# An embedding and interaction tower on eight cores: other packet sizes for one broadcast load, another place for late weights and transposes

## The diff under test

The load of x0 is cut by field group: one DMA for each of the ten groups, over all 128 partitions, in descriptors of 2 KB (before: 12 DMAs of 32 partitions, in descriptors of 4, 6 and 10 KB); they are issued in the order of the pairs. SyncE waits for chunk 1's gathers before it issues layer 2's whole weights and the top layers' small ones. The gathers are counted in four groups rather than three, and ScalarE repeats chunk 1's left rows in two steps, behind the second and behind the third pair. GpSimd takes the copies of chunk 1 ahead of the split of layer 2's weights. Pair 3, which is summed whole, goes from the fourth place to the last but one, so chunk 1's left transposes stand behind the third and its right ones behind the fourth pair (before: the fifth). The low parts of the first six pairs come four pairs later instead of two, and layer 0's outputs of chunk 1 are taken behind pair 8 rather than from pair 7 on.

```diff
-PIECES = ((0, 2), (2, 5), (5, 10))
-GROUPS = ((0, 2), (2, 9), (9, 10))
+PIECES = ((0, 1), (1, 2), (2, 3), (3, 5), (5, 7), (7, 10))
+GROUPS = ((0, 2), (2, 7), (7, 9), (9, 10))
+FIRST_LOW_BEHIND = 4
@@ ORDER
-    (0, "L1"): ((0, None), (1, None), (2, "pool"), (3, None), (4, "pool"), (5, "pool"),
-                (6, "pool"), (7, "tile"), (8, "pool"), (9, "pool")),
+    (0, "L1"): ((0, None), (1, None), (2, "pool"), (4, "pool"), (5, "pool"), (6, "pool"),
+                (7, "tile"), (8, "pool"), (3, None), (9, "pool")),
+SPREAD_ORDER = [g for g, _ in ORDER[0, "L1"]]
+def low_behind(n):
+    return FIRST_LOW_BEHIND if n < CUT else LOW_BEHIND
@@ sums_in_order
-        if n >= LOW_BEHIND and way(ITEMS[n - LOW_BEHIND]):
-            out.append((ITEMS[n - LOW_BEHIND], "low"))
+        out += [(ITEMS[m], "low") for m in range(n + 1) if m + low_behind(m) == n and way(ITEMS[m])]
@@
-LEFT_ROWS_AFTER = (0, "L1", 1)
+LEFT_ROWS_AFTER = {(0, "L1", 1): range(0, 2), (0, "L1", 2): range(2, len(GROUPS))}
 LEFT_AFTER = (0, "L1", 2)
 RIGHT_AFTER = (0, "L1", 4)
-OUTPUTS_AFTER = {(0, "L1", 7): ((1, "L0"), (0, 1, 2)), (0, "L1", 8): ((1, "L0"), (3, 4, 5)),
-                 (0, "L1", 9): ((1, "L0"), (6,))}
+OUTPUTS_AFTER = {(0, "L1", 8): ((1, "L0"), (0, 1, 2, 3, 4, 5)), (0, "L1", 9): ((1, "L0"), (6,))}
@@ sync: load_spread(c, p)
-                at, end = PIECES[p]
-                for q in range(FPT):
-                    row = x0_dram[c, GAT * q + at:GAT * q + at + 1, 0:1]
-                    sp.dma_start(spread[q * QUAD:(q + 1) * QUAD, c, at:end, :].rearrange("p g n -> p (g n)"),
-                                 bass.AP(row.tensor, row.offset, [[0, QUAD], [1, (end - at) * N]])
+                for g in SPREAD_ORDER[slice(*PIECES[p])]:
+                    row = x0_dram[c, g:g + 1, 0:1]
+                    sp.dma_start(spread[:, c, g, :],
+                                 bass.AP(row.tensor, row.offset, [[GAT * N, FPT], [0, QUAD], [1, N]])
                                  ).then_inc(spread_in[c][p], 16)
@@ sync, behind chunk 0's load_spread
+            for n, (at, end) in enumerate(GROUPS):
+                sp.wait_ge(gathered[1][n], 16 * (end - at))
             sp.dma_start(w_sb["L2"][:, :, :], w2).then_inc(whole_in, 16)
             sp.dma_start(wt1c_sb[:, :], wt1c).then_inc(top_in, 16)
@@ gpsimd
-            pool.wait_ge(high_w_ready, 2)
-            pool.tensor_tensor(low_w["L2"]..., to_split["L2"], high_w["L2"]..., ALU.subtract)
             for n, (at, end) in enumerate(GROUPS):
                 pool.wait_ge(gathered[1][n], 16 * (end - at))
             pool.tensor_copy(gat[:, 1, GAT:2 * GAT, :], gat[:, 1, 0:GAT, :]).then_inc(twice_ready, 1)
             pool.wait_ge(twice_ready, len(GROUPS) + 1)
             pool.wait_ge(right_done[0], HALVES)
             pool.tensor_copy(shifted("right"), shifts_of(1)).then_inc(right_rows_ready, 1)
+            pool.wait_ge(high_w_ready, 2)
+            pool.tensor_tensor(low_w["L2"]..., to_split["L2"], high_w["L2"]..., ALU.subtract)
@@ scalar, in the loop over ITEMS
-                if item == LEFT_ROWS_AFTER:
+                if item in LEFT_ROWS_AFTER:
                     act.wait_ge(left_done[0], LEFT_COPIES)
-                    for n in range(len(GROUPS)):
+                    for n in LEFT_ROWS_AFTER[item]:
                         repeat_left(1, n)
```

More of the change, by code:

```diff
@@ L111, in sums_in_order @@
         out.append((x, "main"))
-        if n >= LOW_BEHIND and way(ITEMS[n - LOW_BEHIND]):
-            out.append((ITEMS[n - LOW_BEHIND], "low"))
-    return out + [(x, "low") for x in ITEMS[-LOW_BEHIND:] if way(x)]
+        out += [(ITEMS[m], "low") for m in range(n + 1) if m + low_behind(m) == n and way(ITEMS[m])]
+    return out + [(x, "low") for m, x in enumerate(ITEMS) if m + low_behind(m) >= len(ITEMS) and way(x)]
 SUMS = sums_in_order()
@@ L381, in _ @@
                 gather(1, j)
-            pool.wait_ge(high_w_ready, 2)
-            pool.tensor_tensor(low_w["L2"][:, :, :].rearrange("p t s -> p (t s)"), to_split["L2"],
-                               high_w["L2"][:, :, :].rearrange("p t s -> p (t s)").bitcast(F32),
-                               ALU.subtract).then_inc(low_w_ready, 1)
+            pool.wait_ge(blank_ready, 3)
             for n, (at, end) in enumerate(GROUPS):
@@ L395, in _ @@
             pool.tensor_copy(shifted("right"), shifts_of(1)).then_inc(right_rows_ready, 1)
+            pool.wait_ge(high_w_ready, 2)
+            pool.tensor_tensor(low_w["L2"][:, :, :].rearrange("p t s -> p (t s)"), to_split["L2"],
+                               high_w["L2"][:, :, :].rearrange("p t s -> p (t s)").bitcast(F32),
+                               ALU.subtract).then_inc(low_w_ready, 1)
             for item in ITEMS:
@@ L553, in first_product @@
                 slot = RING_AT[item] % RING
-                dve.wait_ge(spread_in[0][0], 16 * FPT)
+                dve.wait_ge(spread_in[0][0], 16)
                 dve.wait_ge(first_x, PARTS - 1 + 2)
@@ L566, in product @@
                 if item == FIRST_OF[1, "L1"]:
[L567 to L571, removed]
+                    for p, (at, end) in enumerate(PIECES):
+                        dve.wait_ge(spread_in[1][p], 16 * (end - at))
+                for p, (at, end) in enumerate(PIECES):
+                    if item == (0, "L1", SPREAD_ORDER[at]):
+                        dve.wait_ge(spread_in[0][p], 16 * (end - at))
                 if way(item) == "tile":
```

## The program it belongs to

```python
e = stack([tbl_f[ids[:, f]] for f in range(39)], axis=1)      # 512 x 39 x 16
x0 = xk = e
for W, b in ((w0, b0), (w1, b1), (w2, b2)):                   # layers 0, 1, 2
    z = relu(einsum('bhd,bkd,hks->bsd', x0, xk, W) + b[None, :, None])
    xk = z[:, :64, :]                                          # next layer's input
    direct.append(z[:, 64:, :])                                # the last layer: all of z
z = sum(concatenate(direct, axis=1), axis=-1)
h = relu(concatenate([z, dense_ctx], axis=1) @ W_top1 + b_top1)
y = relu(h @ W_top2 + b_top2) @ W_top3
```

## The kernel as it stood

| | before |
|---|---|
| time, median of 3 runs | 129.21 us (127.93 to 130.04) |
| the profiled execution: time, span of its slowest core | 128.81 us, 126.6 us |
| spans of the 8 cores | 122.2 to 126.6 us |
| busy: PE, DVE, POOL, ACT | 100.6, 79.5, 78.0, 63.1 us |
| mean granted TensorE clock of the slowest core | 0.946 |
| DMA moved | 10.67 MB in 4053 packets |

### One profiled run, no edit

One profiled execution on the slowest core, in us unless ns is written; L12 is line 12 of the kernel. 1 busy time (PEld: TensorE's weight loads), 2 busy tenths in 40 slices (PEclk: granted clock), 3 DMA queues, 4 the chain that ended last, 5 costly groups with the idle time before them and its releaser, 6 DMA issues.

```text
span 126.6 us, 1094 instructions; the slowest of 8 cores (122.2 to 126.6 us)
## 1 busy us (share of the span) xinstructions
PE 100.6 (79%) x374; PEld 67.4 (53%) x374; DVE 79.5 (63%) x83; ACT 63.1 (50%) x82; POOL 78.0 (62%) x49
## 2 busy tenths in 40 slices
PE   0039759994840299999955999999999999999992
PEld 0014159982210285955533677666676876766660
DVE  1000094995790025199955898999989899993301
ACT  4001544768500707100899969886998936330200
POOL 1878770578891941930538997789768999910000
PEclk9999977999999559999999999999999999999959
DMA  2797048269997001399997000000000000000000
GB/s 33 248 303 206 6 80 258 29 136 226 254 204 178 6 5 26 51 203 232 220 203 254 3 0 0 5 0 0 0 0 0 0 0 0 0 5 0 0 0 0
DMA packets 4053, 10.67 MB, mean 84 GB/s; under 512 B 1226, under 2 KB 2219, under 8 KB 3644
## 3 DMA queue, kind: packets, MB, share of 16 engines
q1 hardware_dynamic: 3408, 10.45, 33.6%
q0 software_dynamic: 640, 0.16, 1.8%
HBM read 10.44 MB, written 0.16 MB: 84 GB/s over the span
## 4 chain that ended last, share of the span: by engine, by line
PE 60%; POOL 12%; DMA 10%; ACT 9%; issue 6%; DVE 1%; DVEq 0%
PE psum L699 20%; PE psum L689 18%; POOL gat L358 12%; PE psum L707 10%; DMA gat<-table_dram,index 9%; PE psum L662 5%; PE psum L669 3%; ACT high L425 3%; ACT left_rows L410 2%; PE psum L781 2%; ACT psum L462 2%; PE psum L712 2%; DMA ids_sb<-ids_dram 1%; DVE logit L599 1%; ACT left L452 1%
## 5 line engine op out<-in xcount | busy, mean ns | idle before, releaser
L366 POOL TENSOR_TENSOR low<-prod,high 128x1024 fp32r<-128x1024 f32 x21 | 50.0, 2399 | 17.8 <-ACT high L425 17.7
L582 DVE TENSOR_TENSOR prod<-spread,psum 128x1024 f32<-128x1024 f32 x31 | 36.7, 1214 | 2.9 <-ACT psum L462 2.9
L699 PE MATMUL psum<-high,high_w_L 128*128 128x512 f32 x58 | 24.9, 429 | 10.1 <-ACT high L425 10.1
L689 PE MATMUL psum<-prod,w_sb 128*128 128x512 f32 x60 | 28.5, 598 | 2.4 <-DVE prod L556 1.9
L425 ACT ACTIVATE high<-prod 128x1024 fp32r<-128x1024 f32 x21 | 21.9, 1054 | 12.2 <-DVE prod L582 11.8
L358 POOL DMA_INDIRECT gat<-table_dram,index x20 | 20.9, 1046 | 10.3 <-issue 5.5
L699 PE MATMUL psum<-high,low_w_L 128*128 128x512 f32 x58 | 23.3, 402 | 0.0
L707 PE MATMUL psum<-low,high_w_L 128*128 128x512 f32 x58 | 21.6, 453 | 0.0
L699 PEld LDWEIGHTS psum<-high,high_w_L 128*128 128x128 f32 x58 | 11.1, 192 | 16.2 <-issue 9.2
L689 PEld LDWEIGHTS psum<-prod,w_sb 128*128 128x128 f32 x60 | 10.9, 189 | 13.0 <-issue 9.8
L536 DVE TENSOR_TENSOR prod<-left,psum 128x512 f32<-128x512 f32 (+3 forms) x15 | 12.2, 860 | 5.2 <-PE psum L669 5.1
(11 more groups left out here) (46 smaller groups left out, 82.6 us busy)
## 6 DMA issues: line engine op xcount, KB each, us to landing
spread<-x_rows SPq DMA_DIRECT2D x8, 320.0 KB, 8.4
spread<-x_rows SPq DMA_DIRECT2D x8, 192.0 KB, 5.2
spread<-w_split_dram SPq DMA_DIRECT2D x1, 1024.0 KB, 5.9
spread<-x_rows SPq DMA_DIRECT2D x8, 128.0 KB, 3.6
spread<-w_split_dram SPq DMA_DIRECT2D x1, 896.0 KB
w_sb<-w_dram SPq DMA_DIRECT2D x2, 384.0 KB
w_sb<-w0a_dram SPq DMA_DIRECT2D x1, 512.0 KB, 5.0
spread<-w0b_dram SPq DMA_DIRECT2D x1, 512.0 KB, 6.3
```

Of the source, the lines that this page charges most:

```text
L366: pool.tensor_tensor(low[:, h, :, :], prod[:, RING_AT[item] % RING, :, :], high[:, h, :, :].bitcast(F32), ALU.subtract).then_inc(pool_low, 1)
L582: dve.tensor_tensor(to, spread[:, c, g, :].unsqueeze(1).to_broadcast([P, 2, N]), x[c][:, :, :], ALU.mult).then_inc(prod_done, 1)
L689: last = pe.matmul(z[c], w_sb[kind][:, at + t, :], prod[:, RING_AT[item] % RING, t, :], start=starts and t == 0, stop=ends and t == 1)
L699: pe.matmul(z[c], v[kind][:, at + t, :], high[:, h, t, :], start=starts and t == 0 and v is high_w, stop=False)
```

## Timing with the edit

Change in run time: +18.4%.

The kernel after the change takes 152.74 us (152.3 to 153.11, 4 runs), against 129.5 us of the kernel before in the same comparison: ratio 1.184, interval 1.172 to 1.196. It is slower by 23 us, where 7 us less was forecast.

The account below looks back on a forecast made before the run. The prediction took chunk 1's gathers to bound the kernel where the change acts. Earlier gathers, transposes and layer 0 summed to about 7.5 us, counted as 7 for ScalarE's copies and late lows: 122.0 us, between 118.5 and 126.0.

Parts of the forecast that it names:

- the losing case: Chunk 1's pairs and gathers: 2 KB packets halve x0's load rate, filling queues beyond 45 us; about 131 us, chance 0.04.
- What bounds the kernel before: Chunk 1's gathers, behind x0's load and late weights: the last one that counts landed 9.09 us after issue; ScalarE waits.
- Small packets let the gathers in: Chunk 1's gathers: their 64-byte packets pass between 2 KB packets; last gather lands near 36 to 37 us, not 41.
- the sum: Ahead of chunk 1's gathers: 0.5 MB taken out, at 230 GB/s, is 2.2 us; all gains sum to about 7.5 us.
- The gain of the new order: Chunk 1: right transposes end 8 us earlier, layer 1 starts near 62 instead of 69.51 us; 7 us counted in all.
- The stage behind: From chunk 1's layer 1 on: TensorE nearly saturated with the same work, so the gain of 7 us reaches the end.

## Afterwards

### Why the prediction was wrong

The forecast was 122 us, a gain of 7 us, on the argument that chunk 1's gathers, stuck behind x0's load and the late weights, set the pace. What happened is a loss of 23 us (152.74 against 129.5 us).

**The main cause.** The new load of x0 puts the 4 quadrants in the slowest dimension of its source (the first, stepped last), and such a DMA used a quarter of the DMA engines: while chunk 1's x0 came in, the DMA share was 26% at 101 GB/s, where the old form (slowest dimension 32), with some of the top weights beside it, had all 16 busy at 243 GB/s. From its first issue to its landing the load took 32 us (59.67 to 91.96), against at most 15 us before (51.7 to 66.6), and VectorE, ScalarE and TensorE stood for it one behind the other for 27 to 31 us. It was also issued 8 us later than before, as SyncE was still held by chunk 0's load when chunk 1's x0 was ready to be stored. The new load alone, put into the kernel before, took 152.75 us, as long as the whole change with 152.74. The same form with packets of 4 to 10 KB kept the loss (ratio 1.186, share 25%), and truly 2 KB packets with 32 slowest had none (ratio 0.975, share 95%). So it is the pattern and not the packet size. That the count of 4 in it is the cause is read from the share of a quarter: the new form also has its repeats in the middle and writes 128 partitions in one DMA instead of 32, and no run changed one of these by itself. The top weights, written to 128 partitions with 128 rows slowest, moved at 228 GB/s between 65.5 and 70 us of the kernel before, so 128 partitions alone are not slow. Nor does a view here name the engines one by one.

The Trainium skill states this rule, in "DMA: Bandwidth & Descriptors", section "Why a DMA increments its semaphore by 16 and not by 1": the number of engines is the largest count up to 16 that divides the slowest dimensions of both sides. With 4 on the source and 128 on the destination that gives 4, and the measured shares of 25 to 26% agree; with 32 on both sides, as in the old form, it gives 16, and shares of 95% and more agree. The Trainium skill's same page, section "Rules for kernel authors", names an outermost dimension below 16 as what confines a DMA.

**The step that failed** is the unspoken one that x0's load keeps its rate. It fell from 243 to 101 GB/s, and chunk 1's first product of layer 1, which waits for it, came at 92.2 us instead of 67.8. The prediction did name a slow load as the way to lose, at 131 us, but hung it on packets of 2 KB, and dismissed it by the top weights, read as 203 to 254 GB/s in rows of 1 and 2 KB. The slice with 203 was mostly x0's own old load (0.93 MB of the top weights' 1 MB moved behind 66 us), and the weights have 128 rows as their slowest dimension, so they were evidence on packet size and none on this pattern. Even the losing case was too small: it let the load fill the queue in chunk 0 and hold the gathers back, which in fact came in earlier, and left out that chunk 1's load stands on the path ahead of every product of the next stage. On all eight cores its store was issued 6.4 to 7.1 us after x0 was ready, behind chunk 0's slow load and the late weights, and the load followed the store 7.3 us later instead of 2.4 (presumably since the queue was still full; with the new load alone in the kernel before it was 7.6, but the queue was not tried by itself).

**What bounds the kernel before** (chunk 1's gathers, through ScalarE's wait): right as far as the chain shows. ScalarE waited 7.5 us for them on the slowest core. After the change they came in at 38.3 us instead of 41.2 on the slowest core, and the slow load did that: with it alone in the kernel before they came in at 37.0 us in the median of the cores, against 37.4 with the whole change and 41.0 before. That three quarters of the DMA engines were left free for them is the likely reason.

**Small packets let the gathers in**: wrong as to the end of the wait. Expected was the last gather at 36 to 37 us. With packets of truly 2 KB on all engines it was in at 41.0 us (median of the cores), as before; only the first seven of ten groups came earlier. With large packets and the new order it was 39.0 and 39.9 us in two profiles, 1 to 2 us earlier, against the 2.2 us that the sum gave the late weights' new place. Of the whole change only that place alters the traffic ahead of the gathers, but it was not tried by itself. On the slowest cores nothing came earlier: 41.3 and 41.5 us, against 41.2 before.

**The gain of the new order**: the right sign, mis-sized. With the load's old form the order gave 126.43 us against 129.66 us (ratio 0.981, 0.971 to 0.991), 3 us and not 7. On the slowest core the whole gain of the gathers is missing (in at 41.3 to 41.5 us, not at 36 to 37). The left transposes still ran mostly at half clock there (granted 0.57 of full speed on average; 3.3 us for 16, against 1.97 us at the full clock), after TensorE had stood for 4.8 us before the third pair. That core's first product of chunk 1's layer 1 came at 66.8 us, 1.0 us earlier than on the slowest core before. Other cores gained more: over the two profiles with the old load and the new order, the five cores whose granted clock from 36 to 48 us was 0.72 had spans of 122.4 to 125.2 us, the other eleven 118.7 to 122.8 us. Before, seven of the eight cores were at 0.57 to 0.72, with spans of 122.9 to 126.6 us. Over all runs the median span of the cores fell by 3 to 4 us (125.3 to 122.1 and 121.4 us). So the wait for the gathers is still there, and the cores it holds longest set the time. How the rest divides was not tried.

**The stage behind** (what is lost or won ahead of chunk 1's layer 1 reaches the end): right. From the first product of that layer to the end the time was nearly the same, 58.8 us before and 58.0 us after.

### What to carry to other kernels

When a DMA's access pattern is rewritten, read its slowest dimension on both sides before its packet sizes: rolling several copies into one DMA cut its rate here from 243 to 101 GB/s, though the bytes stayed the same. Such a load also holds up what its issuing engine does next, here the store of the next chunk. The mark in a profile is a flat low rate with a low DMA share, together with an issuing engine that is held at each issue. And a rate taken from another transfer is evidence only if the two have the same pattern, not just the same row length.

### What the runs showed of the hardware

- The load at a DMA share of 26%, 4.2 engines by the share, moved 101 GB/s, 24 GB/s an engine; with all 16 busy the old load, and the top weights beside it, had 243 GB/s, 15 GB/s each. A quarter of the engines cost a factor of 2.4 and not of 4.
- SyncE issued the first three of the slow DMAs in 0.5 to 0.6 us each and was then held for about 2.5 us at most of them, which is about what 256 KB take at 101 GB/s (2.6 us). That reads as a full queue, and it delayed everything issued behind it, here the late weights and the store of chunk 1's x0.
- Rows that are neighbours in DRAM and in the destination were joined into one packet even where the pattern listed them as a dimension of their own (4053 packets, unchanged, in two kernels); 256 bytes between the rows kept them apart (5905 packets).
